# Language-model tower: the first projection's third chunk ahead of the token transposes, the fourth behind them

**Trace summary.** How to read it: one execution, slowest core, us unless ns; L and a number is a source line. 1 busy time by engine, 2 the same in 40 slices (tenths; PEclk the granted TensorE clock), 3 DMA queues, 4 the chain that set the end, 5 groups by cost and what they waited for, 6 DMA issues and landing times.

```text
span 91.6 us, 1314 instructions; the slowest of 8 cores (89.0 to 91.6 us)
## 1 busy us (share of the span) xinstructions
PE 80.8 (88%) x452; PEld 66.6 (73%) x452; DVE 62.0 (68%) x116; ACT 43.1 (47%) x93; POOL 49.8 (54%) x75
## 2 busy tenths in 40 slices
PE   5949970899999999999999999999999999998710
PEld 5927850778888778886889989979999877764400
DVE  0142836468259959889999549978468638689860
ACT  4024040392987962888235222124239558568200
POOL 5008778050499988876940080009991800758860
PEclk9999999579999999999999999999999999999998
DMA  0998820699988600000000000000000000030035
GB/s 12 247 200 257 274 68 4 211 226 319 317 208 193 254 0 0 4 0 7 0 7 0 0 0 0 0 0 0 7 0 0 0 0 0 0 115 0 0 136 208
DMA packets 4214, 7.49 MB, mean 82 GB/s; under 512 B 944, under 2 KB 1968, under 8 KB 4208
## 3 DMA queue, kind: packets, MB, share of 16 engines
q1 hardware_dynamic: 3648, 6.63, 25.0%
q10 hardware_dynamic: 432, 0.52, 1.7%
q0 software_dynamic: 128, 0.26, 1.3%
HBM read 6.36 MB, written 1.05 MB: 81 GB/s over the span
## 4 chain that ended last, share of the span: by engine, by line
PE 52%; POOL 19%; DMA 8%; issue 7%; DVE 6%; ACT 3%; DVEq 0%; SPq 0%; POOLq 0%; ACTq 0%
PE acc L641 12%; PE acc L754 11%; POOL wvo_lo L335 9%; PE tr L780 5%; DMA idx<-in_x_idx 5%; DMA xs<-in_emb,idx 3%; PE acc L851 3%; PE acc L702 3%; PE tok L780 3%; POOL xs L315 3%; PE acc L807 3%; PE acc L799 3%; PE acc L800 3%; PE tok L641 2%; POOL ln L351 2%
## 5 line engine op out<-in xcount | busy, mean ns | idle before, releaser
L335 POOL TENSOR_TENSOR wvo_lo<-raw_vo,wvo_hi 128x512 fp32r<-128x512 f32 x6 | 8.9, 1522 | 4.0 <-ACT wvo_hi L448 4.0
L448 ACT ACTIVATE wqk_hi<-acc 128x512 fp32r<-128x512 f32 x8 | 4.8, 598 | 13.2 <-PE acc L754 6.9
L641 PE MATMUL acc<-zt_hi,qk_hi 128*128 128x256 f32 x32 | 9.1, 285 | 0.0
L641 PE MATMUL acc<-zt_lo,qk_hi 128*128 128x256 f32 x32 | 9.0, 280 | 0.0
L641 PE MATMUL acc<-zt_hi,qk_lo 128*128 128x256 f32 x32 | 9.0, 280 | 0.0
L918 DVE TENSOR_TENSOR wqk_lo<-acc,wqk_hi 128x512 fp32r<-128x512 f32 x8 | 5.4, 680 | 4.3 <-ACT wqk_hi L448 4.2
L315 POOL DMA_INDIRECT xs<-in_emb,idx x4 | 5.1, 1270 | 5.4 <-DMA idx<-in_x_idx 4.5
L503 ACT ACTIVATE zt<-tok,bet,gam 128x128 f32<-128x128 f32 x16 | 6.1, 470 | 3.3 <-PE tok L743 3.3
L448 ACT ACTIVATE wqk_hi<-raw_qk 128x1024 fp32r<-128x1024 f32 (+1 forms) x4 | 3.8, 954 | 7.9 <-DMA raw_qk<-in_wqk 7.9
L754 PE MATMUL acc<-vo_hi,zt_hi 128*128 128x512 f32 x16 | 6.5, 409 | 0.2 <-DVE vo_lo L918 0.2
L375 POOL TENSOR_SCALAR raw_qk<-raw_qk 128x512 f32<-128x512 f32 x4 | 2.6, 645 | 7.3 <-DVE raw_qk L1166 7.3
(11 more groups left out here) (190 smaller groups left out, 250.4 us busy)
## 6 DMA issues: line engine op xcount, KB each, us to landing
raw_vo<-in_wvo SPq DMA_DIRECT2D x4, 512.0 KB, 8.6
raw_qk<-in_wqk SPq DMA_DIRECT2D x3, 512.0 KB, 6.4
raw_qk<-in_ffn_w SPq DMA_DIRECT2D x1, 1024.0 KB, 9.9
out<-raw_vo SPq DMA_DIRECT2D x3, 256.0 KB, 2.0
raw_qk<-in_wqk SPq DMA_DIRECT2D x1, 256.0 KB, 4.7
raw_qk<-in_wqk ACTq DMA_DIRECT2D x1, 256.0 KB, 4.9
pos_sb<-in_pos SPq DMA_DIRECT2D x1, 256.0 KB, 7.7
fb_bc<-in_ffn_b SPq DMA_DIRECT2D x1, 256.0 KB, 10.1
```

Of the source, the lines that this page charges most:

```text
L335: pool.tensor_tensor(wvo_lo[:, c, a, :], raw_vo[:, c, a, :], wvo_hi[:, c, a, :].bitcast(F32), ALU.subtract).then_inc(wvo_lo_ready, 1)
L448: return act.activation(dst, src, ACT.Copy, **kw)
L641: ins = pe.matmul(out_ap, l, r, start=(n == 0), stop=(n == len(terms) - 1))
```

**Starting point.**

| | us |
|---|---|
| median of 3 runs (lowest to highest) | 94.12 (93.67 to 99.56) |
| the profiled execution: its own time | 93.36 |
| the profiled execution: span of the slowest core (all cores) | 91.6 (89.0 to 91.6) |
| TensorE busy in the span | 80.8 (88%) |
| VectorE / ScalarE / GpSimd busy | 62.0 / 43.1 / 49.8 |

**Computes.**

```python
# token part, per sequence (512 tokens, E = 128)
x   = emb_table[ids] * sqrt(128) + positional_encoding        # then transposed to (128, 512)
xc  = conv1d(x, conv_w, taps 3, causal) + conv_b              # (128, 512)
sel = softmax(x, axis=channels); ext = einsum('jt,jk->kt', sel, spos)   # once for x, once for xc
h   = concat[x, ext(x), xc, ext(xc)]                          # (512, 512)
# attention, on layernorm(h):  q, k, v projections, causal softmax, o_proj, residual
# feed forward, on layernorm(h): weights and rows rounded to int8 steps, bias, residual
```

**Patch.** TensorE's order: chunk 2 of qk goes ahead of the transposes of x, in full; chunk 3's first term stands between two passes of transposes of xs, one into `tok[0]` (from which x_hi and x_lo are split) and one into `tok[1]` (from which ScalarE copies h's first block, in place of GpSimd's addition). Eight more dummy matmuls stand behind the first load. The loads of chunks 2 and 3 come in halves, chunk 2's ahead of the positions and the convolution's weights, chunk 3's right behind those, without the wait for the last gather; the vo loads wait for the first gather alone. VectorE makes xs in four parts and takes over chunk 2's low parts and one of vo's; GpSimd makes chunk 3's low parts, and only after all of xs is there.

```diff
 # SyncE: loads
             pair(raw_qk, wqk, 1, qk_loaded)
+            by_halves(raw_qk, wqk, 2, qk_loaded)
             sp.dma_start(pos_sb ...); sp.dma_start(conv_f ...); sp.dma_start(conv_bias ...); sp.dma_start(spos_f ...)
-            pair(raw_qk, wqk, 2, qk_loaded)
-            sp.wait_ge(gathered[NT - 1], 16)
-            pair(raw_qk, wqk, 3, qk_loaded)
+            by_halves(raw_qk, wqk, 3, qk_loaded)
+            sp.wait_ge(gathered[0], 16)
             for c in range(NT):
                 pair(raw_vo, wvo, c, vo_loaded)
 # GpSimd
             gather()
-            wqk2_lo_part(1)
-            wqk2_lo_part(0)
-            tok_h()
+            pool.wait_ge(xs_ready, NT)
+            wqk3_lo_part(1)
+            wqk3_lo_part(0)
             wvo_lo_part(0, 1)
             wvo_lo_part(0, 0)
-            wvo_lo_part(1, 1)
             wvo_lo_part(1, 0)
 # ScalarE
-            wq0_hi()
-            weight_hi(raw_qk, wqk_hi, 1, qk_loaded, wqk_hi_ready)
-            weight_hi(raw_qk, wqk_hi, 2, qk_loaded, wqk_hi_ready)
+            wq_hi(0)
+            wq_hi(1)
+            wqk_hi_part(2)
+            wqk_hi_part(3)
             tok_x()
             tok_exp_rows(0, xs)
-            weight_hi(raw_qk, wqk_hi, 3, qk_loaded, wqk_hi_ready)
+            tok_h()
 # TensorE
+                for n in range(WARM_UPS + BRIDGE):      # 34 + 8
+                    if n == WARM_UPS:
+                        pe.wait_ge(q0_loaded, 16)
...
+            qk_terms(2, (0, 1, 2))
             pe.wait_ge(consts, 9)
-            tok_x()
-            qk_terms(2, (0, 1))
+            tok_x(tok[0])
+            qk_terms(3, (0,))
+            tok_x(tok[1])
             tok_conv()
             tok_sel(0)
-            qk_terms(2, (2,))
+            qk_terms(3, (1,))
             tok_conv_t()
-            qk_last(QK_ORDER[0:3])
+            qk_last()
             tok_ext(0)
-            qk_last(QK_ORDER[3:4])
             vo_chunk(0, 0)
             tok_sel(1)
 # VectorE
-            wk0_hi()
+            wk_hi(0)
             wqk_lo_part(0)
-            wqk_lo_part(1)
+            wk_hi(1)
+            wk1_lo()
+            wq1_lo()
+            wqk_lo_part(2)
             small_parts()
             tok_xs()            # now four parts of 128 columns, each after its own gather
             tok_x_lo()
             tok_softmax(0)
-            wqk_lo_part(3)
...
             h_statistics(2, 2)
+            wo_lo_part(1)
             tok_softmax(1)
...
-            zt_parts(1)
             vo_lo_part(2)
             vo_lo_part(3)
+            zt_parts(1)
```

More of the change, by code:

```diff
@@ L46 @@
 WARM_UPS = 34
+BRIDGE = 8
 QK_ORDER = (2, 3, 0, 1)
@@ L171, in program @@
         small_split = sem("small_split")
-        wk0_hi_ready = sem("wk0_hi_ready")
+        wk_hi_ready = sem("wk_hi_ready")
         wqk_hi_ready = sem("wqk_hi_ready")
@@ L177, in program @@
         wvo_lo_ready = sem("wvo_lo_ready")
-        wqk2_lo_ready = sem("wqk2_lo_ready")
+        wk1_lo_ready = sem("wk1_lo_ready")
+        wqk3_lo_ready = sem("wqk3_lo_ready")
         wo_lo_ready = sem("wo_lo_ready")
@@ L266, in pair, with by_halves @@
                 sp.dma_start(dst[:, c, :, :], src[c * P:(c + 1) * P, :, :]).then_inc(loaded[c], 16)
+            def by_halves(dst, src, c, loaded):
+                for a in range(2):
+                    sp.dma_start(dst[:, c, a, :], src[c * P:(c + 1) * P, a, :]).then_inc(loaded[c], 16)
             sp.dma_start(raw_qk[:, 0, 0, :], wqk[0:P, 0, :]).then_inc(q0_loaded, 16)
@@ L282, in _ @@
             sp.wait_ge(wqk_lo_ready, NT - 1)
-            sp.wait_ge(wqk2_lo_ready, 2)
+            sp.wait_ge(wqk3_lo_ready, 2)
             sp.dma_start(raw_f[:, :, :], ffn_w.rearrange("(c p) n -> p c n", p=P)).then_inc(fw_loaded, 16)
@@ L317, in gather, with wqk3_lo_part @@
                         bass.IndirectOffsetOnAxis(ap=idx[:, j:j + 1].bitcast(U32), axis=0)).then_inc(gathered[j], 16)
-            def wqk2_lo_part(a):
-                c = 2
+            def wqk3_lo_part(a):
+                c = NT - 1
                 pool.wait_ge(wqk_hi_ready, c + 1)
                 pool.tensor_tensor(wqk_lo[:, c, a, :], raw_qk[:, c, a, :], wqk_hi[:, c, a, :].bitcast(F32),
[L324 to L330, removed]
+                                   ALU.subtract).then_inc(wqk3_lo_ready, 1)
             def wvo_lo_part(c, a):
@@ L448, in copy, with wq_hi, wqk_hi_part, wvo_hi_part @@
                 return act.activation(dst, src, ACT.Copy, **kw)
[L450 to L457, removed]
+            def wq_hi(c):
+                act.wait_ge(qk_loaded[c] if c else q0_loaded, 16)
+                copy(wqk_hi[:, c, 0, :], raw_qk[:, c, 0, :]).then_inc(wqk_hi_ready, 1)
+            def wqk_hi_part(c):
+                act.wait_ge(qk_loaded[c], 2 * 16)
+                copy(wqk_hi[:, c, :, :], raw_qk[:, c, :, :]).then_inc(wqk_hi_ready, 1)
+            def wvo_hi_part(c):
+                act.wait_ge(vo_loaded[c], 16)
+                copy(wvo_hi[:, c, :, :], raw_vo[:, c, :, :]).then_inc(wvo_hi_ready, 1)
             def tok_exp_rows(n, src):
@@ L469, in tok_x, with tok_h @@
                 copy(x_hi[:, PAD:], tok[0][:, :]).then_inc(x_hi_ready, 1)
+            def tok_h():
+                act.wait_ge(x_ps, 2)
+                copy(h[:, 0, :], tok[1][:, :]).then_inc(h_ready[0], 1)
             def tok_sel(n):
@@ L571, in _ @@
             act.dma_start(raw_qk[:, 0, 1, :], wqk[0:P, 1, :]).then_inc(qk_loaded[0], 16)
-            wq0_hi()
-            weight_hi(raw_qk, wqk_hi, 1, qk_loaded, wqk_hi_ready)
-            weight_hi(raw_qk, wqk_hi, 2, qk_loaded, wqk_hi_ready)
+            wq_hi(0)
+            wq_hi(1)
+            wqk_hi_part(2)
+            wqk_hi_part(3)
             tok_x()
             tok_exp_rows(0, xs)
-            weight_hi(raw_qk, wqk_hi, 3, qk_loaded, wqk_hi_ready)
+            tok_h()
             act.wait_ge(conv_loaded, 3 * 16)
             tok_conv()
-            weight_hi(raw_vo, wvo_hi, 0, vo_loaded, wvo_hi_ready)
+            wvo_hi_part(0)
             tok_sel(0)
-            weight_hi(raw_vo, wvo_hi, 1, vo_loaded, wvo_hi_ready)
+            wvo_hi_part(1)
             tok_exp_rows(1, tok[0][:, :].rearrange("p (j e) -> p j e", j=NT))
             tok_ext(0)
-            weight_hi(raw_vo, wvo_hi, 2, vo_loaded, wvo_hi_ready)
+            wvo_hi_part(2)
             tok_sel(1)
-            weight_hi(raw_vo, wvo_hi, 3, vo_loaded, wvo_hi_ready)
+            wvo_hi_part(3)
             for n in range(NT):
@@ L646, in warm_up @@
                 pe.wait_ge(warm_ready, 1)
-                for _ in range(WARM_UPS):
+                for n in range(WARM_UPS + BRIDGE):
+                    if n == WARM_UPS:
+                        pe.wait_ge(q0_loaded, 16)
                     pe.matmul(tr[1][:, 0:P], q_t[:, 0, 0:P], q_t[:, 0, 0:P], start=True, stop=True)
@@ L653, in keep_warm, with tok_x @@
                     pe.matmul(s_bank[LATE[0]][:, :], q_t[:, 0, cols(LATE[0])], w_t[:, 0, :], start=True, stop=True)
-            def tok_x():
-                pe.wait_ge(xs_ready, 1)
+            def tok_x(bank):
                 for j in range(NT):
-                    ins = pe.transpose(tok[0][:, cols(j)], xs[:, j, :], ident[:, :])
+                    pe.wait_ge(xs_ready, j + 1)
+                    ins = pe.transpose(bank[:, cols(j)], xs[:, j, :], ident[:, :])
                 ins.then_inc(x_ps, 1)
@@ L662, in tok_sel @@
                 pe.wait_ge(tok_norm, n + 1)
-                if n:
-                    pe.wait_ge(h_ready[1], 1)
+                pe.wait_ge(h_ready[n], 1)
                 for j in range(NT):
@@ L694, in qk_terms @@
                         pe.wait_ge(wqk_hi_ready, c + 1)
-                    elif c == 2:
-                        pe.wait_ge(wqk2_lo_ready, n)
+                        if c < 2:
+                            pe.wait_ge(wk_hi_ready, c + 1)
+                    elif c == NT - 1:
+                        pe.wait_ge(wqk3_lo_ready, 1)
+                    elif c == 1 and n == 1:
+                        pe.wait_ge(wk1_lo_ready, 1)
                     else:
                         pe.wait_ge(wqk_lo_ready, c + 1)
-                    if c == 0 and n == 0:
-                        pe.wait_ge(wk0_hi_ready, 1)
                     for j in range(NT):
@@ L703, in qk_terms, with qk_last @@
                                   start=(c == 0 and n == 0), stop=False)
-            def qk_last(tiles):
+            def qk_last():
                 c = NT - 1
[L708 to L711, removed]
+                pe.wait_ge(wqk3_lo_ready, 2)
+                for j in QK_ORDER:
                     pe.matmul(acc[j][:, :], wqk_lo[:, c, 0, cols(j)], wqk_hi[:, c, 1, :], start=False, stop=True)\
@@ L725, in vo_chunk @@
                     if pair == 0 and n == 1:
-                        pe.wait_ge(wvo_lo_ready if c < 2 else wo_lo_ready, 2 * c + 1 if c < 2 else c - 1)
+                        pe.wait_ge(wo_lo_ready if c else wvo_lo_ready, c if c else 1)
```

(22 more changed lines are left out.)

**After the run.** New time over old: 1.059, so slower.

| | before | after |
|---|---|---|
| median of 5 executions, us | 94.12 (93.67 to 99.88) | 99.01 (98.72 to 99.25) |
| ratio, 95% interval | | 1.059 (1.043 to 1.075), slower |
| profiled execution, its own time / slowest core's span | 93.36 / 91.6 | 98.9 / 96.4 |
| the changed kernel timed again on two chips, median of the executions in which no core's mean granted clock was below 0.9, us | 93.4 and 93.5 | 92.5 and 92.6 |
| its ratio there, 95% interval | | 0.993 (0.989 to 0.997) and 0.995 (0.989 to 1.000) |

In each of the five executions of the changed kernel two or four cores worked at a granted clock of 0.87 on average, and they alone set the time, while the first ratio leaves out the two long executions of before (99.56 and 99.88 us; the other three took 93.67 to 94.12), for which no clocks are on record.

A forecast was written before the change was run, and what follows sets the result against it. The prediction took TensorE to be starved, then in short supply where the change acts, and to bound the second half in order. The convolution's 1.8 us earlier start gave 93.7 - 1.8 = 91.9 us, range 90.4 to 93.3.

The forecast's parts named there:

- TensorE starves for 3 us and comes back at a lower clock; chunk 2's matmuls fill that.: Before the transposes of x: TensorE idles 3.07 us awaiting xs, then runs slower; chunk 2's twelve matmuls fill 2.8 us.
- The convolution starts at 18.2 instead of 20.04.: After the transposes of x, taking about 0.6 us at full clock instead of 1.08, the convolution starts 1.8 us earlier.
- The ungated loads do xs no harm.: At the gathers: xs has about 1.5 us to spare, so ungated loads may delay the last gather a little without cost.
- The named way to the other side: Ungated loads of chunk 3 and vo push xs past 18.5 us; TensorE idles and slows: about 94.5 us.
- 1.5 to 2.2 us survive into the second half.: Of the convolution's earlier start, 1.5 to 2.2 us remain in the second half, which changes little.
- The 1.8 us: The convolution's predicted earlier start, about 18.2 instead of 20.04 us, subtracted whole from the kernel's time.
- TensorE has eight matmuls less and will wait some.: TensorE does eight qk matmuls less, not all gained: it waits for ScalarE and VectorE at the second softmax's transposes.
- GpSimd reaches the layer norm some 2 us earlier.: GpSimd loses one low part of about 1.4 us and an addition, so reaches the layer norm some 2 us earlier.

**Why the prediction was wrong.**

**The main cause of the measured 99.01 us is a fall of TensorE's granted clock in two or four of the eight cores, in all five executions; in the profiled one it goes from 1.00 to 0.81 at about 32 us.** The fallen cores took 95.8 to 97.3 us at a mean clock of 0.865 to 0.877, all others 88.9 to 91.3 us. When the same kernel was timed again, executions without a fall took 92.5 and 92.6 us in the median and those with one 98.9 to 100.5. 0.81 is neither of the two levels of 2.4 GHz (1.00) and 1.2 GHz (0.50). TensorE is busy without a pause from there nearly to the end, so all that follows stretches: from the second softmax's transposes to the end a fallen core took 69.5 us (26.94 to 96.4) and an unfallen one of the same execution 63.3 us (26.11 to 89.4), 6.2 us less. The Trainium skill, TensorE: Matmul & The Clock Gate, Part 1: The HAM clock gate, tells of a peak-current limiter that takes a die to 13/16 of the clock, which is 0.81, when three or more of its cores run dense matmuls, and holds it there while the load lasts. The trace agrees on the level and on its staying as long as TensorE is busy; it differs on the extent, since here cores 0 and 1 of the die fell and cores 2 and 3 kept 1.000 and 0.999. The prediction took the clock at full in the second half and had no term for this; this is the step that made the forecast of 91.9 us miss.

**How much of it belongs to the change is only partly settled.** The kernel before falls as well (93.4 us clean, 99.9 to 101.9 us fallen): never in 19 executions on one chip, in 10 of 46 on two others, and two of its five executions in the first measurement, 99.56 and 99.88 us, are as long as fallen ones. The changed kernel fell in 12 of 25 on those two chips, and with its eight dummy matmuls taken out in 0 of 18. Filling the pause doesn't bring the fall by itself: before with twelve real matmuls in it fell in 0 of 12. So the counts point to the change as written making the fall likelier, and to its dummies as the part that does it; why, and why the first measurement met the fall five times in five, stays open. Where nothing fell the changed kernel takes 0.993 (0.989 to 0.997) and 0.995 (0.989 to 1.000) of the time before: 0.5 to 0.7% faster, not the 2.4% that 91.9 against the median of 94.12 us would be, nor the 1.9% against the 93.7 that the sum started from.

Step by step:

- *TensorE starves for 3 us and comes back at a lower clock; chunk 2's matmuls fill that.* Right. In one profile of the changed kernel without a fall TensorE waits at most 0.35 us for xs on any core, in another up to 0.92, where it waited 2.25 to 3.13 us before; and on the slowest core of both the granted clock stays in its highest tenth behind it, up to the last slice. With chunk 2 put back behind the first transposes, everything else as changed, the wait is 2.4 us and the clock 0.50 from 17 to 20 us again, and the kernel took 96.68 us against 93.48 of before. But useful work in the pause earned little more than useless work did: before with twelve matmuls in it whose result nothing reads took 0.995 (0.990 to 1.000) and 0.997 (0.992 to 1.003) of its time.
- *The convolution starts at 18.2 instead of 20.04.* About right: 16.9 to 17.7 over the eight cores of the first of these profiles, 17.4 to 18.8 over those of the second. One part of the sum was off: the transposes took 0.84 to 1.12 us and not 0.6, since they now start before the last part of xs is there (at 15.13 and not 16.1 on the slowest core). And 20.04 was the latest start of the eight cores before (17.47 to 20.04).
- *The ungated loads do xs no harm.* Right within the limit that was named, 18.5 us: on the slowest core xs was there at 15.74 against 16.19 before. In the other of these profiles it came at 16.88 on the slowest core, and TensorE waited 0.92 us for it; the median over the cores was 15.17 before and 15.6 and 15.7 in the two. No run parts the loads from the other changes around the gathers. The named way to the other side, xs later than 18.5 us, didn't happen.
- *1.5 to 2.2 us survive into the second half.* This failed, by the size, even without the fall. The 1.8 us were read on the slowest core, which had the latest convolution of all. A core's clock either drops to half behind the pause or not: in the clean executions on the second chip, 46 of the 88 core spans of before kept a mean clock of 0.984 or more and took 88.3 us in the median, the other 42 took 90.8; of the changed kernel's, 46 of 48 kept it, and took 89.8. So the mean core gained nothing (89.8 us before and after), and the slowest core went only from 91.6 to 90.65 us in the median. The profiles show the same: on the five cores whose clock dropped the convolution began at 19.13 us in the median, 1.7 us later than after, and 0.6 us of that was lost again by the last transposes of z, which leaves 1.1.
- *TensorE has eight matmuls less and will wait some.* Right in kind, too small in size. The stretch from the convolution's start to the last transposes of z took 27.0 to 27.1 us on seven cores of before (28.3 on the other) and 27.6 on all eight after; on core 1, at full clock in both, 17.47 to 44.45 and 17.65 to 45.22. TensorE's busy time in it fell there by 1.25 us (26.80 to 25.55), less than the 1.9 us that eight matmuls at 0.235 would give, and its waits grew from 0.2 to 2.0 us: 1.3 for the second softmax, 0.3 for its selector's low part, 0.4 for z's low part, all on VectorE. At the second softmax both sides moved: counted from the convolution's start, TensorE came to its transposes 1.05 us earlier, and VectorE had it ready 0.5 us later (its normalisation took 1.26 us where it took 0.80 to 0.86 on seven of the eight cores before, and 1.53 on the other). GpSimd's low parts run around it in both kernels, so what stretched it no run isolates. The work removed from TensorE there bought nothing.
- *GpSimd reaches the layer norm some 2 us earlier.* It came 2.8 us earlier on the slowest core (30.32 against 33.11), but 2.4 of that is the earlier convolution; counted from there it is 0.4, and the first transposes of z, which follow the layer norm, come 0.4 us later than before (15.8 against 15.4 us behind the convolution's start).

**What to carry to other kernels.**

Look at how the cores of one profile spread before pricing a stall: if some drop the clock behind it and some don't, filling it brings only the slowest core down to the others, here 1 us of the 1.8 that were read on the slowest. A matmul moved ahead of a join shortens the rest only where TensorE, and not the vector engines, ends the waits behind it. In a kernel that keeps TensorE busy on all cores, compare the granted clock of every core and several executions on more than one chip first; a fall to 0.81 costs 6 us here, more than any run of this case gained.

**What the runs showed of the hardware.**

- The fall comes mostly in neighbouring pairs of cores (0 and 1, 2 and 3, or 4 and 5), one or two pairs of the chip: so in 26 of the 27 fallen executions whose clocks are on record, and in one of these 26 cores 0 to 3, a whole die, fell. In the 27th cores 6 and 7 were low as well (0.89 and 0.905), beside 0, 1, 4 and 5. Its count differs by chip: 0 of 19 executions of the kernel before on one, 6 of 17 and 4 of 29 on two others.
- Eight matmuls of ones, under 1 us in all and some 27 us ahead of the fall of the profiled execution, go with it: 12 of 25 executions with them, 0 of 18 without. The Trainium skill, TensorE: Matmul & The Clock Gate, Part 1: The HAM clock gate, has it that operands of all ones don't trip the limiter; no run here put a ones-only kernel to the test, and what the eight change in the rest of the program is open.
- Behind a wait of 2.8 to 3.1 us for xs, cores 1 and 5 of the kernel before kept a granted clock of 1.00 and core 0 went to 0.50: the same pause, either outcome, in one execution.
